# A fused attention and mixture-of-experts kernel: fp16 halves in the attention projections, a plain recurrent state, another order on VectorE

## The chip, the cores and the metric

The kernel runs on one core of one Trainium2 chip. Its time is the device time of one execution in microseconds (us); over several runs the median is taken. The profile is that of one execution.

## What is computed

One decoder layer on 4,096 tokens (4 sequences of 1,024) of 256 features. The layer norm of x feeds two branches, gated linear attention with a dense MLP, and a mixture of 8 experts of which each token takes 2, and both are added to x. The attention, cut to what matters here:

```python
def _rms(x, w):
    return x * jax.lax.rsqrt(jnp.mean(x * x, axis=-1, keepdims=True) + EPS) * w
h = _rms(x, attn_norm_w)
q, k, v = (h @ Wq, h @ Wk, h @ Wv)
glog = jax.nn.log_sigmoid(h @ Wgk1 @ Wgk2 + bgk2) / 16.0
b = jnp.cumsum(g, axis=3)                      # g: glog in chunks of 64 tokens, 4 heads
qe = q * jnp.exp(b) * scale
A = jnp.where(mask, jnp.einsum('bhncd,bhnsd->bhncs', qe, k * jnp.exp(-b)), 0.0)
o_intra = jnp.einsum('bhncs,bhnsd->bhncd', A, v)
def step(S, xs):                               # one chunk after the other
    qe_c, k_c, v_c, b_c = xs
    blast = b_c[:, :, -1, :]
    o_inter = jnp.einsum('bhcd,bhde->bhce', qe_c, S)
    kd = k_c * jnp.exp(blast[:, :, None, :] - b_c)
    return S * jnp.exp(blast)[..., None] + jnp.einsum('bhcd,bhce->bhde', kd, v_c), o_inter
g_out = h @ Wg
o = _rms(o_intra + o_inter, gnorm_w) * (g_out * jax.nn.sigmoid(g_out))
x2 = o @ Wo + x
scores = xn @ w_router.T                       # the experts' router, from the same rows
```

## The kernel before

**Stages.** The attention takes the 32 tiles of 128 tokens one after the other (some 0 to 315 us of the span). Behind it run 16 units of 256 tokens of the dense MLP and 40 units of gathered tokens of the experts (`step`); these stages are not touched. While the attention runs, the weights of the MLP (expert 0) are staged and split too, with `amax_up`, `amax_dn`, `scale_up`, `lo_up` and others between the first tiles.

**Order.** Nothing is scheduled by a program: each engine has its own `body(h, q, i)`, written out by hand, and runs it in that order; semaphores join the engines. Pass i of `body` holds five tiles at once: the layer norm of tile i, the rows and transposes of i-1 (`l`), the projections and gates of i-2 (`a`), the scores and the recurrent state of i-3 (`b`), the output norm of i-4 (`c`), the second residual of i-5 (`d`). Passes 0 to 7 are written out; passes 8 to 31 are three rounds of a hardware loop over 8 passes.

**A pass on TensorE** (lines 1247 to 1322): transpose of `ke` (L1257); the projections qk, 18 matmuls of 128 columns for gate, q and k and 6 for the router (`three`, L1237 to L1239, into bank 1); the scores of tile b (L1276), its state updates (L1283); the transposes of `xr` (L1290); the projections vg, 6 matmuls of 512 columns (into bank 2); the transposes of `og` (L1302); the output of tile b, first its part from the state (L1309), then that within the chunk (L1314); the output projection wo (`three`, bank 7). `three(out, hi, lo, whi, wlo)` multiplies two numbers that are each split in a high and a low part, as hi times whi, hi times wlo and lo times whi; the parts are of the 4-byte type fp32r here, and of fp16 in the later stages.

**A pass on VectorE** (lines 909 to 1020) has 26 instructions: `ss`, `rh`, `xr`, `x2`, `xn`, `gs`, `og1`, `s2e`, `st`, `sbd` (first chunk), `mv`, `at`, `tst`, `sbd` (second chunk), two `ve`, `mu`, `scores`, `tst`, `fac`, `gl`, `bs`, `ol_`, `xl`, `qe`, `ke`. The profile prints `x2` as x, `og1` as og, `ol_` as ogT_l. `sbd` is the recurrent state (128 rows: 4 heads of 32; 64 columns), scaled and spread into a block-diagonal 128x256 with the mask `hmask`, so that one matmul serves the 4 heads.

**ScalarE** makes in turn `ken`, `sq2`, `au`, `e1`, `le`, `xh`, `v_sb`, `oh_`, `eg`, `gs1`, `eb`, `enb`, `sq`, `n_sb`, `sig`. **GpSimd** makes `rhp`, `r2`, `og`, `b_sb`, `sd`, `xs` and `qbd` (the masked queries, 128x4x128, for the scores).

**Start.** SyncE's queue first loads the rows of tiles 0 and 1 and the attention's weights, then those of expert 0 (`weights(0)`); the rows of tile t+2 are loaded in pass t. VectorE scales the weights, ScalarE rounds them to `w1h`, VectorE takes the rest as `w1l`, and only then `body` begins; after pass 1 `amax_up(0)` waits for expert 0's weights.

## Time and profile before

| what | us |
|---|---|
| median of 3 runs (lowest, highest) | 1003.7 (1000.7, 1004.96) |
| the profiled execution, its time | 1002.88 |
| its span, first to last instruction | 1001.1 |
| TensorE busy in the span | 900.6 (90%) |
| VectorE busy | 649.2 (65%) |
| ScalarE busy | 532.6 (53%) |
| GpSimd busy | 520.2 (52%) |
| granted TensorE clock, mean | 0.967 of full |

The span is the time from the first to the last instruction; the execution's time has 1.8 us around it. An engine's busy share is a mean over stages that differ: VectorE is busy nearly all the time in the attention and little in the experts' stage.

### The profile page before, as it was taken

What the parts mean: (1) busy time and instruction counts of PE and PEld (TensorE: products, weight loads), DVE (VectorE), ACT (ScalarE), POOL (GpSimd) and SP (SyncE); (2) the same over time, 40 slices, a digit from 0 to 9 for tenths busy, and PEclk for the clock granted to TensorE, in tenths of its full rate; (3) what the DMA queues carried; (4) which work ended last, traced back from release to release, by engine and by line L of the source; (5) the groups of instructions that cost most, each with busy time, mean ns of one, the idle gap of its engine ahead of it and who ended that gap; (6) DMA issues with size and microseconds to landing.
All of it is one profiled execution on the core that took longest, in us unless ns stands there. A gap on an engine that the chain in (4) does not pass through costs nothing.

```text
span 1001.1 us, 26789 instructions
## 1 busy us (share of the span) xinstructions
PE 900.6 (90%) x8289; PEld 760.9 (76%) x8290; DVE 649.2 (65%) x1586; ACT 532.6 (53%) x1192; POOL 520.2 (52%) x677
## 2 busy tenths in 40 slices
...
GB/s 147 52 114 73 65 66 64 63 61 64 171 43 32 113 30 92 85 122 132 134 121 46 44 49 47 47 47 42 41 50 45 47 46 41 42 44 44 25 19 1
DMA packets 64127, 65.37 MB, mean 65 GB/s; under 512 B 18736, under 2 KB 59216, under 8 KB 64048
## 3 DMA queue, kind: packets, MB, share of 16 engines
...
q10 hardware_dynamic: 704, 0.79, 0.2%
q14 instruction: 37, 0.30, 0.1%
...
## 4 chain that ended last, share of the span: by engine, by line
PE 52%; DVE 16%; issue 16%; DMA 7%; POOL 4%; ACT 2%; SPq 1%; DVEq 1%; POOLq 0%; ACTq 0%
PE bank L1237 16%; PE bank L1239 15%; PE bank L1238 15%; DMA xg<-rows 5%; PE bank L1396 2%; DMA xin<-in_x 2%; DVE pm L860 1%; PE bank L1445 1%; PE bank L1444 1%; DVE ss L918 1%; DVE x L932 1%; DVE ogT_l L1005 1%; DVE st L956 1%; POOL rhp L497 1%; DVE hid L1146 1%
## 5 line engine op out<-in xcount | busy, mean ns | idle before, releaser
L1237 PE MATMUL bank<-xT_h,wall 128*128 128x256 f16 (+1 forms) x1232 | 331.3, 269 | 14.0 <-DVE hid L1146 12.4
L1239 PE MATMUL bank<-xT_h,wall 128*128 128x256 f16 (+1 forms) x1232 | 331.0, 269 | 0.0
L1238 PE MATMUL bank<-xT_l,wall 128*128 128x256 f16 (+1 forms) x1232 | 329.7, 268 | 0.0
L1237 PEld LDWEIGHTS bank<-xT_h,wall 128*128 (+1 forms) x1232 | 121.9, 99 | 33.8 <-DVE hid L1146 13.3
L1146 DVE SCALAR_TENSOR_TENSOR hid<-bank,usc,sg 128x512 f32<-128x512 f32 (+1 forms) x112 | 79.2, 707 | 99.3 <-PE bank L1239 95.4
L1237 PE MATMUL bank<-wall,hT_h 128*128 (+1 forms) x515 | 140.4, 273 | 1.8 <-DVE hT_h L1130 1.6
L1238 PE MATMUL bank<-wall,hT_h 128*128 (+1 forms) x515 | 140.4, 273 | 0.0
L1239 PE MATMUL bank<-wall,hT_l 128*128 (+1 forms) x515 | 140.4, 273 | 0.0
L1239 PEld LDWEIGHTS bank<-xT_h,wall 128*128 (+1 forms) x1232 | 121.9, 99 | 18.1 <-issue 0.7
L1238 PEld LDWEIGHTS bank<-xT_l,wall 128*128 (+1 forms) x1232 | 122.4, 99 | 13.4
L614 POOL DMA_INDIRECT out_x<-yo,ids x71 | 114.2, 1609 | 27.8 <-issue 26.0
L788 ACT ACTIVATE sg<-bank,usc 128x512 f32<-128x512 f32 (+1 forms) x112 | 73.2, 653 | 92.5 <-PE bank L1239 88.6
L1135 DVE SCALAR_TENSOR_TENSOR xT_l<-bank,xT_h 128x512 f16<-128x512 f32 (+1 forms) x56 | 36.3, 648 | 127.4 <-ACT xT_h L778 127.3
L577 POOL COPY usc<-ext 128x2 f32 (+1 forms) x56 | 22.2, 397 | 170.8 <-DVE hid L1152 170.5
L761 ACT ACTIVATE hT_h<-hid 128x512 f16<-128x512 f32 (+1 forms) x168 | 99.2, 591 | 16.7 <-DVE hid L1146 12.5
L773 ACT ACTIVATE yo<-bank,ysc 128x256 f32<-128x256 f32 x103 | 43.4, 467 | 94.3 <-PE bank L1445 91.2
L624 POOL DMA_INDIRECT meta<-pairs,slot_i x64 | 72.4, 1131 | 28.6 <-issue 19.2
L580 POOL DMA_INDIRECT xg<-rows,idg x71 | 72.5, 1021 | 23.7 <-issue 23.7
L1126 DVE TENSOR_TENSOR hT_l<-hid,hT_h 128x512 f16<-128x512 f32 (+1 forms) x112 | 71.5, 639 | 0.0
L1149 DVE SCALAR_TENSOR_TENSOR hid<-bank,usc,sg 64x256 f32<-64x256 f32 (+1 forms) x56 | 26.3, 470 | 59.6 <-ACT sg L792 58.5
L790 ACT ACTIVATE sg<-bank,usc 64x256 f32<-64x256 f32 (+1 forms) x56 | 25.2, 450 | 69.1 <-PE bank L1239 68.9
L497 POOL TENSOR_TENSOR rhp<-rh,half 128x4 f32<-128x4 f32 x32 | 35.2, 1101 | 44.8 <-DVE rh L921 42.3
...
## 6 DMA issues: line engine op xcount, KB each, us to landing
...
```

Of the source, the lines that this page charges most:

```text
L497: g.tensor_tensor(rhp[:], rh[:], half[:], ALU.pow).then_inc(sem("rhp_ready"), 1)
L580: g.indirect_dma_start(out=xg[:, x_.q, a, :], out_offset=None, in_=rows, in_offset=bass.IndirectOffsetOnAxis(ap=idg[:, x_.q, a:a + 1], axi ...
L614: g.indirect_dma_start(out=out, out_offset=bass.IndirectOffsetOnAxis(ap=ids[:, w.q, a:a + 1], axis=0), in_=yo[:, w.q, a, :], in_offset=Non ...
L624: g.indirect_dma_start(out=meta, out_offset=bass.IndirectOffsetOnAxis(ap=slot_i[:, m_, k:k + 1], axis=0), in_=pairs[:, m_, k, :], in_offse ...
L761: s.activation(hT_h[:, m_.q, 2 * n:2 * n + 2, 0:w], hid[:, g_, 0:2 * w].rearrange("p (c n) -> p c n", c=2), ACT.Copy).then_inc(sem("hth_re ...
L773: s.activation(yo[:, y.q, a, :], bank[5 + y.q][:, a * D:(a + 1) * D], ACT.Copy, scale=ysc[:, y.q, a:a + 1]).then_inc(sem("y_ready"), 1)
L788: s.activation(sg[:, g_, 0:2 * w], gb[:, 0:2 * w], ACT.Silu, scale=usc[:, m_.q, 0:1]).then_inc(sem("sg_ready"), 1)
L1126: v.tensor_tensor(hT_l[:, m_.q, 2 * n:2 * n + 2, 0:w], hid[:, g_, 0:2 * w].rearrange("p (c n) -> p c n", c=2), hT_h[:, m_.q, 2 * n:2 * n + ...
L1146: v.scalar_tensor_tensor(hid[:, g_, 0:2 * w], vb[:, 0:2 * w], usc[:, m_.q, 1:2], sg[:, g_, 0:2 * w], ALU.mult, ALU.mult).then_inc(sem("h_r ...
L1237: m.matmul(outp, hi, whi, start=first, stop=False, skip_group_check=True)
L1238: m.matmul(outp, hi, wlo, start=False, stop=False, skip_group_check=True)
L1239: return m.matmul(outp, lo, whi, start=False, stop=last, skip_group_check=True)
```

## The change

It does four things. **The projections qk and vg** (and the router) take fp16 halves: the rows x times 1024 as `xh` and `xl`, the weights as `w1h` and `w1l`, each of three groups of columns (`SECT`) scaled by 8192 over its largest magnitude. The largest magnitudes are found at the start: VectorE reduces, TensorE spreads over the partitions, VectorE reduces and makes the factors `fw3`, `ew3`, `bgs`, `qsc`, `neg`; the inverse factors are applied where bank 1 and bank 2 are read. The output projection keeps fp32r, under the names `woh` and `wol`. **The recurrent state** is kept plain: `sts`, 128x64 per chunk, takes the place of `sbd`, and the output's part from the state is 4 matmuls for each chunk, one for each head, of the masked queries `qbd` with `sts`; `qe` no longer waits for `o_done`, `qbd` does in place of `a_done`. **VectorE's order** changes inside a pass, and passes 0 and 1 stand apart: pass 0 goes ahead of the weights' scaling, pass 1 behind the factors and ahead of the `w1l`; `amax_up(0)` moves behind pass 2. **The loads** of the rows of tiles 2 and 3 go ahead of `weights(0)` on SyncE's queue. One memset of GpSimd that was there twice is gone.

```diff
...
+        SECT = ((0, P), (P, 3 * P + 2 * DV), (3 * P + 2 * DV, 3 * P + 2 * DV + E))
...
-        w1h = over("w1h", [P, KD, NC1], F32R)
-        w1l = over("w1l", [P, KD, NC1], F32R)
+        w1h = over("w1h", [P, KD, CO], F16)
+        w1l = over("w1l", [P, KD, CO], F16)
+        woh = over("woh", [P, KD, D], F32R)
+        wol = over("wol", [P, KD, D], F32R)
...
-        xh = over("xh", [P, 2, KD, P], F32R)
-        xl = over("xl", [P, 2, KD, P], F32R)
+        xh = over("xh", [P, 2, KD, P], F16)
+        xl = over("xl", [P, 2, KD, P], F16)
...
-        sbd = over("sbd", [P, 2, NH, dv])
+        sts = over("sts", [P, 2, dv])
...
+            load(Tile(0, 2))
+            load(Tile(0, 3))
             weights(0)
...
-                if i + 2 < NT:
+                if 2 <= i and i + 2 < NT:
                     load(t.back(-2))
...
-                    wait(pool, sem("a_done"), a.i - 1)
+                    wait(pool, sem("o_done"), a.i - 1)
                     g.tensor_tensor(qbd[:, a.q % 2, :, :], rep(qe[:, a.q % 2, :], 1, NH), rep(hmask[:], 2, P), ALU.mult).then_inc(sem("qbd_ready"), 1)
...
-            for k in range(KD):
-                act.wait_ge(sem("w1_scaled"), k + 1)
-                s.activation(w1h[:, k, :], w1r[:, k, :], ACT.Copy).then_inc(sem("w1_hi"), 1)
+            act.wait_ge(sem("fw_ready"), 1)
+            for g_, (c0, c1) in enumerate(SECT):
+                s.activation(w1h[:, :, c0:c1], w1r[:, :, c0:c1], ACT.Copy, scale=fw3[:, g_:g_ + 1]).then_inc(sem("w1_hi"), 1)
+            act.wait_ge(sem("wo_scaled"), KD)
+            s.activation(woh[:], w1r[:, :, CO:NC1], ACT.Copy).then_inc(sem("wo_hi"), 1)
...
-                    s.activation(au[:], bank[1][:, 0:P], ACT.Abs, bias=bgk[:]).then_inc(sem("au_ready"), 1)
+                    if i == 2:
+                        act.wait_ge(sem("sc_cols"), 3)
+                    s.activation(au[:], bank[1][:, 0:P], ACT.Abs, bias=bgk[:], scale=ew3[:, 0:1]).then_inc(sem("au_ready"), 1)
...
-                    s.activation(xh[:, lp].rearrange("p k n -> p (k n)"), bank[0][:, 0:D], ACT.Copy).then_inc(sem("xh_ready"), 1)
+                    s.activation(xh[:, lp].rearrange("p k n -> p (k n)"), bank[0][:, 0:D], ACT.Copy, scale=XS).then_inc(sem("xh_ready"), 1)
...
-                    s.activation(v_sb[:, ap, :], bank[2][:, 0:DV], ACT.Copy).then_inc(sem("v_ready"), 1)
+                    s.activation(v_sb[:, ap, :], bank[2][:, 0:DV], ACT.Copy, scale=ew3[:, 1:2]).then_inc(sem("v_ready"), 1)
...
-                    s.activation(eg[:], bank[2][:, DV:2 * DV], ACT.Exp, scale=-1.0).then_inc(sem("eg_ready"), 1)
+                    s.activation(eg[:], bank[2][:, DV:2 * DV], ACT.Exp, scale=neg[:]).then_inc(sem("eg_ready"), 1)
...
-                    v.tensor_tensor(gs[:, bp, :], bank[2][:, DV:2 * DV], sig[:], ALU.mult).then_inc(sem("gs_ready"), 1)
+                    v.scalar_tensor_tensor(gs[:, bp, :], bank[2][:, DV:2 * DV], ew3[:, 1:2], sig[:], ALU.mult, ALU.mult).then_inc(sem("gs_ready"), 1)
...
-                    v.scalar_tensor_tensor(sbd[:, 0], rep(tst[:], 1, NH), fac[:], rep(hmask[:], 2, dv), ALU.mult, ALU.mult).then_inc(n, 1)
...
+                    v.tensor_scalar(sts[:, 0, :], tst[:], fac[:], None, ALU.mult).then_inc(n, 1)
...
-                    v.scalar_tensor_tensor(sbd[:, 1], rep(tst[:], 1, NH), eb[:, bp, CH - 1:CH], rep(hmask[:], 2, dv), ALU.mult, ALU.mult).then_inc(n, 1)
...
+                    v.tensor_scalar(sts[:, 1, :], tst[:], eb[:, bp, CH - 1:CH], None, ALU.mult).then_inc(n, 1)
...
+                    v.tensor_scalar(scores[:, bass.ds(a.i, 1), :].rearrange("p o e -> p (o e)"), bank[1][:, 3 * P:3 * P + E], ew3[:, 2:3], None, ALU.mult).then_inc(sem("sc_ready"), 1)
...
-                    v.tensor_tensor(gl[:], mu[:], le[:], ALU.subtract).then_inc(sem("gl_ready"), 1)
+                    v.scalar_tensor_tensor(gl[:], mu[:], ew3[:, 0:1], le[:], ALU.mult, ALU.subtract).then_inc(sem("gl_ready"), 1)
...
-                    v.tensor_tensor(xl[:, lp].rearrange("p k n -> p (k n)"), bank[0][:, 0:D],
-                                    xh[:, lp].rearrange("p k n -> p (k n)").bitcast(F32), ALU.subtract).then_inc(sem("xl_ready"), 1)
+                    v.scalar_tensor_tensor(xl[:, lp].rearrange("p k n -> p (k n)"), bank[0][:, 0:D], XS,
+                                           xh[:, lp].rearrange("p k n -> p (k n)"), ALU.mult, ALU.subtract).then_inc(sem("xl_ready"), 1)
...
-                    v.scalar_tensor_tensor(qe[:, ap, :], bank[1][:, P:2 * P], QSCALE, eb[:, ap, :], ALU.mult, ALU.mult).then_inc(sem("qe_ready"), 1)
+                    v.scalar_tensor_tensor(qe[:, ap, :], bank[1][:, P:2 * P], qsc[:], eb[:, ap, :], ALU.mult, ALU.mult).then_inc(sem("qe_ready"), 1)
...
-                    v.tensor_tensor(ke[:, ap, :], bank[1][:, 2 * P:3 * P], enb[:], ALU.mult).then_inc(sem("ke_ready"), 1)
-            for i in range(2 * U):
+                    v.scalar_tensor_tensor(ke[:, ap, :], bank[1][:, 2 * P:3 * P], ew3[:, 1:2], enb[:], ALU.mult, ALU.mult).then_inc(sem("ke_ready"), 1)
+            body(0, 0, 0)
+            dve.wait_ge(wsem, 16 * 12)
+            dve.wait_ge(sem("gk_done"), 2)
...
+            for g_, (c0, c1) in enumerate(SECT):
+                v.tensor_reduce(pw[:, g_, :], w1r[:, :, c0:c1], AX, ALU.max, apply_absolute_value=True).then_inc(sem("pw_steps"), 1)
...
+            dve.wait_ge(sem("pw_steps"), 3)
+            v.tensor_reduce(pw3[:], pw[:], AX, ALU.max).then_inc(sem("pw_ready"), 1)
...
+            dve.wait_ge(sem("pw_all"), 1)
+            v.tensor_reduce(am3[:], bank[1][:, 0:3 * P].rearrange("p (g n) -> p g n", g=3), AX, ALU.max).then_inc(sem("aw_steps"), 1)
+            dve.wait_ge(sem("aw_steps"), 1)
+            v.tensor_scalar(ag3[:], am3[:], TINY, None, ALU.max).then_inc(sem("aw_steps"), 1)
+            dve.wait_ge(sem("aw_steps"), 2)
+            v.reciprocal(ia3[:], ag3[:]).then_inc(sem("aw_steps"), 1)
+            v.tensor_scalar(ew3[:], ag3[:], 1.0 / (WS * XS), None, ALU.mult).then_inc(sem("aw_steps"), 1)
+            dve.wait_ge(sem("aw_steps"), 4)
+            v.tensor_scalar(fw3[:], ia3[:], WS, None, ALU.mult).then_inc(sem("fw_ready"), 1)
+            v.tensor_scalar(bgs[:], ia3[:, 0:1], bgk[:], WS * XS, ALU.mult, ALU.mult).then_inc(sem("sc_cols"), 1)
+            v.tensor_scalar(qsc[:], ew3[:, 1:2], QSCALE, None, ALU.mult).then_inc(sem("sc_cols"), 1)
+            v.tensor_scalar(neg[:], ew3[:, 1:2], -1.0, None, ALU.mult).then_inc(sem("sc_cols"), 1)
+            dve.wait_ge(sem("cst"), NCST)
+            body(0, 1, 1)
+            dve.wait_ge(sem("fw_ready"), 1)
+            for g_, (c0, c1) in enumerate(SECT):
+                dve.wait_ge(sem("w1_hi"), g_ + 1)
+                v.scalar_tensor_tensor(w1l[:, :, c0:c1], w1r[:, :, c0:c1], fw3[:, g_:g_ + 1], w1h[:, :, c0:c1], ALU.mult, ALU.subtract).then_inc(sem("w1_lo"), 1)
+            dve.wait_ge(sem("wo_hi"), 1)
+            v.tensor_tensor(wol[:], w1r[:, :, CO:NC1], woh[:].bitcast(F32), ALU.subtract).then_inc(sem("wo_lo"), 1)
...
-                if i == 1:
+                if i == 2:
                     amax_up(0, 0)
-                if i == 2:
                     amax_dn(0)
...
+            pe.wait_ge(sem("pw_ready"), 1)
+            for g_ in range(3):
+                ins = m.matmul(bank[1][:, g_ * P:(g_ + 1) * P], pw3[:, g_:g_ + 1].to_broadcast([P, P]), ident[:], start=True, stop=True)
+            ins.then_inc(sem("pw_all"), 1)
...
-                        m.matmul(bank[5][c_ * CH:(c_ + 1) * CH, 0:DV], qe[:, bp, c_ * CH:(c_ + 1) * CH], sbd[:, c_].rearrange("p h e -> p (h e)"),
-                                 start=True, stop=False, skip_group_check=True)
+                        t_ = slice(c_ * CH, (c_ + 1) * CH)
+                        for n in range(NH):
+                            m.matmul(bank[5][t_, n * dv:(n + 1) * dv], qbd[:, bp, n, t_], sts[:, c_, :], start=n == 0, stop=False, skip_group_check=True)
...
-                        ins = three(bank[7][:, 0:D], oh_[:, k, :], ol_[:, k, :], w1h[:, k, CO:NC1], w1l[:, k, CO:NC1], k == 0, k == KD - 1)
+                        ins = three(bank[7][:, 0:D], oh_[:, k, :], ol_[:, k, :], woh[:, k, :], wol[:, k, :], k == 0, k == KD - 1)
...
```

VectorE, the top of a pass in the loop, before and then after:

```order
L918 TENSOR_REDUCE ss<-sq 128x4
L921 TENSOR_SCALAR rh<-ss 128x4
L924 REGISTER_ALU
L49 REGISTER_ALU x2
L927 TENSOR_SCALAR xr<-xin,mv,sd 128x256
```

```order
L917 TENSOR_REDUCE ss<-sq 128x4
L920 REGISTER_ALU
L49 REGISTER_ALU x2
L923 TENSOR_SCALAR xr<-xin,mv,sd 128x256
L927 TENSOR_SCALAR rh<-ss 128x4
```

The rows `xr` of the next tile now stand between `ss` and `rh`.

VectorE further down in the same pass, before and then after (`st` and `mv` are the layer norm's statistics, `at` the masked scores, `tst` the running state, `s2e` a norm):

```order
L950 TENSOR_SCALAR s2e<-s_106 128x1
L955 ISA
L956 BN_STATS st<-xin 128x6
L959 ISA
L49 REGISTER_ALU
L965 SCALAR_TENSOR_TENSOR sbd<-tst,fac,hmask 128x256
L967 BN_AGGR mv<-st 128x2
L972 TENSOR_TENSOR at<-bank,bmask 128x256
L975 REGISTER_ALU
L976 SCALAR_TENSOR_TENSOR tst<-tst,fac,bank 128x64
L978 REGISTER_ALU
L979 SCALAR_TENSOR_TENSOR sbd<-tst,eb,hmask 128x256
```

```order
L962 TENSOR_SCALAR s2e<-s_118 128x1
L964 ISA
L969 TENSOR_TENSOR at<-bank,bmask 128x256
L971 BN_AGGR mv<-st 128x2
L974 REGISTER_ALU
L975 SCALAR_TENSOR_TENSOR tst<-tst,fac,bank 128x64
L978 REGISTER_ALU
L982 TENSOR_SCALAR mu<-bank,bgs 128x128
L984 REGISTER_ALU
L986 TENSOR_SCALAR ve<-mv 128x1
L988 REGISTER_ALU
L989 TENSOR_SCALAR sts<-tst,eb 128x64
```

The statistics `st` have moved up, ahead of `og1`, so they are not among the rows after; `mv` stands behind `at`, and `mu` and one `ve` stand ahead of the second `sts`. `fac` (L1003) has moved from ahead of `gl` to behind it.

TensorE, the transposes of `og`, the output of tile b and the start of wo, before and then after:

```order
L1302 MATMUL bank<-ident,og 128x128 x2
L1309 MATMUL bank<-sbd,qe 64x256 x2
L1314 MATMUL bank<-v_sb,at 64x64 x8
L1237 MATMUL bank<-w1h,ogT_h 128x256
```

```order
L1351 MATMUL bank<-ident,og 128x128 x2
L1360 MATMUL bank<-sts,qbd 64x64 x8
L1364 MATMUL bank<-v_sb,at 64x64 x8
L1281 MATMUL bank<-woh,ogT_h 128x256
```

In place of 2 matmuls of 256 columns there are 8 of 64 columns, the 4 heads of one chunk in a row, each with its own weights from `qbd`.

## Rows read from the trace of the kernel before

**Rows 1.** Windows, 160 to 300 us: us, busy PE, PEld, DVE, ACT, POOL; clock, DMA share, GB/s.
```profile
160.00:300.00 140.00, 132.82 (x1368) 106.13 (x1367) 131.00 (x432) 88.58 (x283) 94.44 (x116) 1.00 0.25 79
```

**Rows 2.** Timeline of VectorE, one steady tile: start us, us, engine line op out<-in.
```profile
203.77 0.40 DVE L918 TENSOR_REDUCE ss<-sq 128x4 f32<-128x256 f32 x1
204.21 0.59 DVE L921 TENSOR_SCALAR rh<-ss 128x4 f32<-128x4 f32 x1
...
206.53 0.42 DVE L956 BATCH_NORM_STATS2 st<-xin 128x6 f32<-128x256 f32 x1
207.08 0.48 DVE L965 SCALAR_TENSOR_TENSOR sbd<-tst,fac,hmask 128x256 f32<-128x256 f32 x1
...
208.34 0.79 DVE L979 SCALAR_TENSOR_TENSOR sbd<-tst,eb,hmask 128x256 f32<-128x256 f32 x1
...
210.08 0.94 DVE L1002 TENSOR_TENSOR_SCAN bs<-smask,gl 128x128 f32<-128x128 f32 x1
...
211.59 0.28 DVE L1017 SCALAR_TENSOR_TENSOR qe<-bank,eb 128x128 f32<-128x128 f32 x1
...
211.98 0.40 DVE L918 TENSOR_REDUCE ss<-sq 128x4 f32<-128x256 f32 x1
```

**Rows 3.** Timeline of GpSimd, the same tile.
```profile
208.11 0.73 POOL L513 TENSOR_TENSOR b_sb<-x,xs 128x256 f32<-128x256 f32 x1
```

**Rows 4.** Timeline of VectorE, the tile after a loop jump.
```profile
155.77 0.17 DVE L921 TENSOR_SCALAR rh<-ss 128x4 f32<-128x4 f32 x1
...
161.43 0.43 DVE L1002 TENSOR_TENSOR_SCAN bs<-smask,gl 128x128 f32<-128x128 f32 x1
```

**Rows 5.** Timeline of TensorE, the same tile; in brackets its wait and the releaser.
```profile
204.11 0.30 PE L1237 MATMUL bank<-xh,w1h 128*128 128x128 f32 x1
...
206.85 0.65 PE L1276 MATMUL bank<-qbd,ke 128*64 128x256 f32 x4
...
209.79 0.65 PE L1309 MATMUL bank<-sbd,qe 128*64 128x256 f32 x4
...
210.37 0.68 PE L1314 MATMUL bank<-v_sb,at 64*64 64x64 f32 x16
...
211.39 0.39 PE L1237 MATMUL bank<-w1h,ogT_h 128*128 128x256 f32 x1 [0.34 <-DVE ogT_l L1005]
```

**Rows 6.** Groups by line and form, 160 to 300 us: xcount | busy us, mean ns | idle before.
```profile
L1309 PEld LDWEIGHTS bank<-sbd,qe 128*64 128x64 f32 x68 | 3.4, 134 | 4.0 <-DVE tst L994 1.8 <-DVE sbd L979 1.5 <-issue 0.5
```

**Rows 7.** Timeline of TensorE in the expert stage, fp16 weights, 128 columns moving.
```profile
929.97 0.23 PE L1237 MATMUL bank<-xT_h,wall 128*128 128x128 f16 x1
...
932.88 0.23 PE L1237 MATMUL bank<-xT_h,wall 128*128 128x128 f16 x1
```

**Rows 8.** Timeline of ScalarE, the steady tile of rows 2.
```profile
209.68 0.38 ACT L705 ACTIVATE v_sb<-bank 128x256 f32<-128x256 f32 x1 [1.03 <-PE bank L1239]
...
211.13 0.31 ACT L720 ACTIVATE eb<-bs 128x128 f32<-128x128 f32 x1
```

**Rows 9.** Groups by line and form, whole span; columns as in rows 6.
```profile
L773 ACT ACTIVATE yo<-bank,ysc 128x256 f32<-128x256 f32 x103 | 43.4, 467 | 94.3 <-PE bank L1445 91.2 <-remote 3.1
...
L989 DVE TENSOR_SCALAR mu<-bank,bgk 128x128 f32<-128x128 f32 x32 | 10.8, 337 | 0.0
```

**Rows 10.** Timeline of VectorE, start-up: columns as in rows 2.
```profile
11.09 0.35 DVE L846 TENSOR_SCALAR w1r<-w1r,gnw_sb 128x256 f32<-128x256 f32 x1
...
23.67 3.09 DVE L860 TENSOR_REDUCE pm<-stage_u 128x2 f32<-128x2816 f32 x1 [4.18 <-DMA stage_u<-in_wup]
...
30.70 0.43 DVE L956 BATCH_NORM_STATS2 st<-xin 128x6 f32<-128x256 f32 x1 [2.92 <-DMA xin<-in_x]
...
39.43 0.43 DVE L972 TENSOR_TENSOR at<-bank,bmask 128x256 f32<-128x256 f32 x1 [2.27 <-PE bank L1276]
```

**Rows 11.** Timeline of VectorE: first instruction of passes 8 and 32.
```profile
86.94 0.41 DVE L918 TENSOR_REDUCE ss<-sq 128x4 f32<-128x256 f32 x1
...
287.59 0.40 DVE L918 TENSOR_REDUCE ss<-sq 128x4 f32<-128x256 f32 x1
```

More of the change, by code:

```diff
@@ L918, in body @@
                     v.tensor_reduce(ss[:], sq[:].rearrange("p (h e) -> p h e", h=NH), AX, ALU.add).then_inc(sem("ss_ready"), 1)
-                    dve.wait_ge(sem("ss_ready"), c.i + 1)
-                    wait(dve, sem("rhp_ready"), c.i)
-                    v.tensor_scalar(rh[:], ss[:], 1.0 / dv, 1e-6, ALU.mult, ALU.add).then_inc(sem("rh_ready"), 1)
                 if 0 <= i - 1 < NT:
@@ L927, in body @@
                     v.tensor_scalar(xr[:, lp, :], xin[:, l.q, :], mv[:, lp, 0:1], sd[:, lp, 1:2], ALU.subtract, ALU.mult).then_inc(sem("xr_ready"), 1)
+                if C and part in (None, 0):
+                    dve.wait_ge(sem("ss_ready"), c.i + 1)
+                    wait(dve, sem("rhp_ready"), c.i)
+                    v.tensor_scalar(rh[:], ss[:], 1.0 / dv, 1e-6, ALU.mult, ALU.add).then_inc(sem("rh_ready"), 1)
                 if 0 <= i - 5 < NT and part in (None, 0):
@@ L946, in body @@
                                     rep(rhp[:], 2, dv), ALU.mult).then_inc(sem("og1_ready"), 1)
+                if B:
+                    n = sem("st_steps")
+                    wait(dve, sem("o_done"), b.i)
+                    wait(dve, n, 5 * b.i)
+                    v.tensor_scalar(sts[:, 0, :], tst[:], fac[:], None, ALU.mult).then_inc(n, 1)
                 if 0 <= i - 5 < NT and part in (None, i - NT - 3):
@@ L976, in body @@
                     v.scalar_tensor_tensor(tst[:], tst[:], fac[:], bank[4][:, 0:dv], ALU.mult, ALU.add).then_inc(n, 1)
[L977 to L979 removed]
+                if A:
+                    dve.wait_ge(sem("qk_done"), a.i + 1)
+                    dve.wait_ge(sem("au_ready"), a.i + 1)
+                    if i == 2:
+                        dve.wait_ge(sem("sc_cols"), 3)
+                    v.tensor_scalar(mu[:], bank[1][:, 0:P], bgs[:], 0.0, ALU.add, ALU.min).then_inc(sem("mu_ready"), 1)
                 if S:
```

76 lines of the change are left out of this document (40 added, 36 removed).

## The prediction

> **What bounds the kernel now.** I read the windows by stage first, to find where an engine has no air, then VectorE's timeline of one tile beside those of TensorE and ScalarE, then the waits at the start. The attention's loop is the stage that the change touches. Between 160 and 300 us VectorE is busy 131.0 of 140 us and TensorE 132.8, at the full granted clock and a DMA share of 0.25 [rows 1]: two engines are nearly full, and neither transfers nor the clock decide. A tile takes 211.98 - 203.77 = 8.21 us [rows 2], and 24 of the 32 tiles lie in the loop; passes 8 to 31 take 287.59 - 86.94 = 200.65 us [rows 11], which is 24 times 8.21 and some 3.6 us at the turns of the loop. From `ss` to `ss` VectorE starts one instruction behind the other. Three cycles run through each tile, and all are almost equally long:
>
> - VectorE by itself: 8.21 us, without slack.
> - TensorE by itself: it waits only at wo, 0.34 us, for `ol_` [rows 5]. So it works 7.87 us.
> - Across the engines: `ke`, its transpose, qk, the scores, vg, then on ScalarE `v_sb` to `eb`, then `qe` and `ke` again. `eb` ends at 211.13 + 0.31 = 211.44 and `qe` starts at 211.59 [rows 2, 8], so this cycle is at most 0.15 us shorter: about 8.06.
>
> A gain in one cycle alone would therefore bring next to nothing; the new tile is as long as the longest of the three after the change.
>
> **VectorE's cycle.** `st` starts at 206.53 and lasts 0.42, and the first `sbd` starts only 0.13 after its end [rows 2], because what follows waits for `st`'s result; that wait goes, since `og1`, `sts` and `s2e` now lie between: -0.15. The first `sbd` lasts 0.48 [rows 2]. A `sts` of 64 columns with one scalar column was never run here; the nearest rows are the 256-column scaling at 0.35 [rows 10] above and a 4-column `rh` at 0.17 below [rows 4]. I take 0.25, nearer the small one: -0.23. The second `sbd` takes 0.79 where it runs beside GpSimd's `b_sb` [rows 2, 3], so `sts` saves 0.44 to 0.54 if it finds GpSimd idle, and about 0.15 if it has to sit the addition out. `rh` takes 0.59 here and 0.17 where nothing runs beside it [rows 2, 4]; with `xr` ahead of it, that stall is filled with work: -0.3. On the other side five operations (`gs`, `scores`, `gl`, `qe`, `ke`) get a scalar column: `mu`, 128 columns of PSUM with such a column, takes 0.34 and `qe`, without, 0.28 [rows 2, 9], so +0.06 each, +0.3. `xl` keeps its size. Sum, with the small value for the second `sts`: 8.21 - 0.15 - 0.23 - 0.15 - 0.3 + 0.3 = 7.68 with all other stalls as now, and about 7.2 if the scan `bs` (0.94 here, 0.43 without company [rows 2, 4]) gets out of GpSimd's way.
>
> The stretched instructions all have GpSimd streaming beside them, and `rh` shows that a one-tensor operation of four columns is held too. The Trainium skill says the same as a rule (GPSIMD Engine Reference, § 1. Specifications): GpSimd's way into SBUF is shared with VectorE, and VectorE's instructions in a 2-port mode or with two SBUF inputs contend with it. By its page VectorE: DVE Perf Modes, § The perf-mode tier table, an fp32 `tensor_scalar` in SBUF is such a 2-port one. By that rule `sts` stays exposed like `sbd`, which speaks against the larger of the two savings; that is the first rival.
>
> **TensorE's cycle.** qk and the router are 24 matmuls with 128-column weights, and take 206.85 - 204.11 = 2.74 us, 0.114 each [rows 5]. In the expert stage the same pattern in fp16, two products on one weight and one on another, runs 33 matmuls in 932.88 - 929.97 = 2.91 us, 0.088 each [rows 7]: -0.63. vg has 512 columns moving, and no row has that in fp16; by the 128-column price the bounds are 0 and -0.15 (6 times 0.026), and I take -0.05, near 0 because four times as many columns stream on each weight. Against this stands the output's part from the state. It takes 0.58 us now (209.79 to 210.37), as 4 instructions [rows 5]; it becomes 16 instructions of 64 columns, each with a new weight of 64 columns. The neighbour within the chunk, 16 instructions with weights of 64x64 and 64 columns moving, takes about 0.6 [rows 5], so the lower bound is +0. The upper one is all weight loads in a row: 16 times 0.134 [rows 6] is 2.14, +1.56. The neighbour's instructions change the 64 output rows each time and the new ones every eighth time; I take 16 times 0.06 = 1.0, nearer to the neighbour, which has the same count and columns: +0.4. Sum: 7.87 - 0.63 - 0.05 + 0.4 = 7.6. `wo` waits for `ol_` no longer, since the longer output part covers `oh_`.
>
> **The cycle across the engines.** It holds qk and vg, but not the output: -0.68. `qe` and `ke` add 0.12. On ScalarE `v_sb` and `eg` get a scalar column; `yo`, of the same size out of PSUM with such a column, takes 0.467 against 0.38 for `v_sb` [rows 8, 9], +0.08 each, +0.16. Sum: 8.06 - 0.68 + 0.28 = 7.66. `qbd` waits for `o_done` of a tile whose output ended a pass earlier, so for nothing.
>
> The longest gives **7.7 us a tile** in place of 8.21, with 0.04 for three that never line up: 24 times 0.51 = **-12.2 us**.
>
> **The start.** VectorE now waits 4.18 us for expert 0's weights and 2.92 for the rows of tile 2 [rows 10]. Both go: the rows are loaded ahead, the reduction moves behind pass 2. In their place comes work that was not there: three reductions over 1808 columns of weights (about 2.0 us, by the 3.09 for 2816 columns [rows 10]), spreading and six small steps (about 2 us), and ScalarE's rounding, which waits for all of it; so qk of the first tile starts some 3.5 us later, and VectorE then waits for it in pass 2. I put the start of pass 3 at 1 us later than now. There `at` no longer waits 2.27 us for the scores [rows 10], since TensorE has done them during the reductions. Passes 5 and 6 lie on VectorE and save 0.5 each, passes 4 and 7 0.2 each. Together -1.3 - 1.0 - 0.4, say **-3** (0 to -7). The two loads pulled ahead on SyncE's queue delay expert 0's weights by their own length, which the move of the reduction covers; without that cover it would be a wait in pass 2.
>
> **Behind the loop** passes 32 and 33 have the same VectorE steps, **-0.8**. The later stages keep all their instructions, and their loads are released by progress, not by time, so they follow.
>
> **Sum.** 1002.88 - 12.2 - 3 - 0.8 = 986.9 us for the profiled execution. Its time lies 0.8 below the median of the runs, so the median is about 987.7; I say **987**. Unknown costs: 7.2 to 8.1 us a tile (-24 to -3), the start 0 to -7.
>
> **Rivals.**
>
> 1. *GpSimd keeps what VectorE saves.* `sts` waits for `b_sb` or `og`, `rh` and `xr` both wait for `qbd`, the scan for `xs`: 8.21 - 0.15 - 0.23 - 0.15 + 0.3 = 7.98 a tile, -5.5, with -2.5 elsewhere 995. For it: three of 26 instructions are stretched now, 0.31 + 0.42 + 0.51 = 1.2 us a tile [rows 2, 4]. Against it: `xr` has two scalar columns and no second tensor, and the order moves the stretched ones to other places.
> 2. *The output's 16 small matmuls become the bound: slower.* Where their weight loads are not hidden, TensorE's tile is 7.87 - 0.68 + 1.56 = 8.75, +0.54 a tile, +13, with -3 from the start 1013 (7.19 is 7.87 - 0.68). It decides from the point where the part costs 8.21 - 7.19 + 0.58 = 1.6 us, 0.1 us per instruction. For it: a new weight for each 64 columns, four heads in a row onto the same 64 output rows. Against it: the loads of the state's update and of the output within the chunk, as many, stay hidden [rows 5].
> 3. *What the loop gains is lost in front of it or behind it.* The longer chain to the first qk holds all passes up to 4, +5, while the loop gains only the -5.5 of rival 1: about 1002, no change.
>
> **How the numbers follow.** Forecast 0.66, rival 1 0.14, rival 2 0.11, rival 3 0.09. Within 0.5% (about what a measurement of this kernel can tell from no change) is 998.7 to 1008.7. Faster: the forecast and rival 1 but for a little, 0.79; the same 0.09; slower 0.12. The range reaches from 972 (7.2 us a tile, -5 at the start) to 1001 and leaves out rival 2 and the outermost gains.
>
> **What would show it.** In the profile after: a tile of 7.5 to 7.9 us from `ss` to `ss`; `sts` at 0.25, or 0.5 and more if rival 1 holds; 24 qk matmuls in some 2.1 us; the output's part at 1.0 us, over 1.6 if rival 2 holds; `qe` waiting for `eb`, or TensorE without a wait at wo; pass 8 beginning at 83 to 85 us; and the stretch behind pass 32 as long as now. The forecast is wrong if one of the three cycles kept its length, above all the one across the engines, whose ScalarE part only grows.

## The result and the profile after

The changed kernel takes 972.1 us (median of 4 runs, 970.9 to 973.3) where the kernel before, beside it on the same chip, takes 1004.3: a ratio of 0.967 (0.963 to 0.971), -32 us where -16.7 was forecast (1003.7 to 987). The profiled execution took 970.87 us, with a span of 969.0 and a mean granted clock of 0.970 of full.

VectorE's timeline at the starts of passes 4, 8, 32 and 35 (start us, us, engine line op out<-in) splits the change by stage; `ss` starts each pass:

```profile
44.04 0.41 DVE L917 TENSOR_REDUCE ss<-sq 128x4 f32<-128x256 f32 x1
...
79.38 0.41 DVE L917 TENSOR_REDUCE ss<-sq 128x4 f32<-128x256 f32 x1
...
256.60 0.41 DVE L917 TENSOR_REDUCE ss<-sq 128x4 f32<-128x256 f32 x1
...
304.49 0.42 DVE L917 TENSOR_REDUCE ss<-sq 128x4 f32<-128x256 f32 x1
```

| stretch | before | after | change | forecast |
|---|---|---|---|---|
| up to pass 8 [rows 11] | 86.94 | 79.38 | -7.6 | -3 |
| passes 8 to 31 [rows 11] | 200.65 | 177.22 | -23.4 | -12.2 |
| pass 32 to the end of the span | 713.5 | 712.4 | -1.1 | -0.8 |

A steady tile takes 7.12 us in place of 8.21 ([rows 2]; the tile below, 220.18 - 213.07, is one of 7.11). The windows in the loop, columns as in [rows 1], show VectorE at 19.54 of 20 us, where the same window before has 19.28, and TensorE with gaps:

```profile
160.00:180.00 20.00, 19.07 (x256) 13.54 (x252) 19.54 (x75) 15.47 (x49) 14.85 (x20) 1.00 0.24 79
```

VectorE, one steady tile, the instructions that the prediction spoke of:

```profile
213.07 0.41 DVE L917 TENSOR_REDUCE ss<-sq 128x4 f32<-128x256 f32 x1
213.39 0.77 DVE L923 TENSOR_SCALAR xr<-xin,mv,sd 128x256 f32<-128x256 f32 x1
214.08 0.16 DVE L927 TENSOR_SCALAR rh<-ss 128x4 f32<-128x4 f32 x1
...
215.98 0.24 DVE L958 TENSOR_SCALAR sts<-tst,fac 128x64 f32<-128x64 f32 x1
...
217.11 0.54 DVE L989 TENSOR_SCALAR sts<-tst,eb 128x64 f32<-128x64 f32 x1
...
217.96 0.47 DVE L1001 SCALAR_TENSOR_TENSOR gl<-mu,ew,le 128x128 f32<-128x128 f32 x1
218.35 0.15 DVE L1003 TENSOR_TENSOR fac<-eb,keep 128x1 f32<-128x1 f32 x1
218.47 0.42 DVE L1007 TENSOR_TENSOR_SCAN bs<-smask,gl 128x128 f32<-128x128 f32 x1
...
219.12 0.41 DVE L1015 SCALAR_TENSOR_TENSOR xl<-bank,xh 128x256 f16<-128x256 f32 x1
219.65 0.35 DVE L1021 SCALAR_TENSOR_TENSOR qe<-bank,qsc,eb 128x128 f32<-128x128 f32 x1
...
220.18 0.41 DVE L917 TENSOR_REDUCE ss<-sq 128x4 f32<-128x256 f32 x1
```

`rh` takes 0.16 and the scan `bs` 0.42, where they took 0.59 and 0.94. In their place `xr` is stretched to 0.77 and the second `sts` to 0.54, beside these two of GpSimd (and `gl` to 0.47, 0.34 in o_fp16 below):

```profile
212.97 1.04 POOL L542 TENSOR_TENSOR qbd<-qe,hmask 128x512 f32<-128x512 f32 x1 [0.39 <-DVE qe L1021]
...
216.88 0.72 POOL L521 TENSOR_TENSOR og<-og,gs 128x256 f32<-128x256 f32 x1
```

TensorE in the same tile: `ke`'s transpose, the first and the last of the 18 qk matmuls, the first and the last of the router, then the scores, which stand behind them:

```profile
213.28 0.32 PE L1304 MATMUL bank<-ident,ke 128*128 128x128 f32 x1
213.44 0.22 PE L1281 MATMUL bank<-xh,w1h 128*128 128x128 f16 x1
...
214.40 0.22 PE L1283 MATMUL bank<-xh,w1l 128*128 128x128 f16 x1
214.45 0.17 PE L1281 MATMUL bank<-w1h,xh 128*128 128x8 f16 x1
...
214.58 0.17 PE L1283 MATMUL bank<-w1h,xl 128*128 128x8 f16 x1
214.68 0.65 PE L1325 MATMUL bank<-qbd,ke 128*64 128x256 f32 x4
```

The 24 matmuls take 214.68 - 213.44 = 1.24 us, where they took 2.74 [rows 5]: 0.056 for each one of 128 columns and 0.025 for each of the router's, and some 0.08 more until the scores start. The waits of TensorE, 130 to 256 us (engine line <- releaser: us in total, times, longest us), now name GpSimd, at the transposes of `og`; at wo it waits no more:

```profile
PE bank L1351 <- POOL og L521: 5.1, 14, 0.7
PE bank L1339 <- DVE xr L923: 1.9, 2, 1.1
```

### The profile page after: what moved, and what is told of

Read it like the earlier page. It is cut to its first block, busy times and chain, and to the rows that moved or that the text cites. A ratio compares the mean times of both kernels' runs of the same rounds, so it can differ in the third digit from the quotient of the medians.

```text
span 969.0 us, 27564 instructions
## 1 busy us (share of the span) xinstructions
PE 859.4 (89%) x8679; PEld 711.2 (73%) x8680; DVE 628.3 (65%) x1600; ACT 540.1 (56%) x1194; POOL 509.8 (53%) x676
## 4 chain that ended last, share of the span: by engine, by line
PE 51%; issue 18%; POOL 11%; DVE 7%; DMA 6%; ACT 3%; SPq 1%; POOLq 0%; DVEq 0%; ACTq 0%
PE bank L1281 16%; PE bank L1283 15%; PE bank L1282 15%; DMA xg<-rows 5%; POOL rhp L511 3%; PE bank L1448 2%; POOL qbd L542 2%; POOL og L521 2%; POOL xs L537 2%; DVE pm L859 2%; PE bank L1497 1%; PE bank L1496 1%; POOL b_sb L527 1%; DVE hid L1190 1%; ACT wall L679 1%
## 5 line engine op out<-in xcount | busy, mean ns | idle before, releaser
L594 POOL DMA_INDIRECT xg<-rows,idg x71 | 72.7, 1024 | 23.9 <-issue 23.9
L511 POOL TENSOR_TENSOR rhp<-rh,half 128x4 f32<-128x4 f32 x32 | 32.6, 1020 | 51.1 <-DVE rh L927 51.0
```

The lines of the kernel that those rows point to most:

```text
L511: g.tensor_tensor(rhp[:], rh[:], half[:], ALU.pow).then_inc(sem("rhp_ready"), 1)
L594: g.indirect_dma_start(out=xg[:, x_.q, a, :], out_offset=None, in_=rows, in_offset=bass.IndirectOffsetOnAxis(ap=idg[:, x_.q, a:a + 1], axi ...
```

## The experiments

The tile is the steady distance from `ss` to `ss` in each run's own trace, and pass 35's start says how long the attention took in it. The kernel before ran at 1004 to 1023 us on the chips of these runs, so times are compared as ratios to it on the same chip; where a forecast was written in us, it is read against 1004.

| kernel | tile us | start of pass 35, us | ratio to before (95%) |
|---|---|---|---|
| before | 8.21 | 335.75 | 1 |
| changed | 7.12 | 304.49 | 0.967 (0.963 to 0.971) |
| u_fp32r: without fp16 | 8.32 | 337.01 | 1.001 (0.998 to 1.003) |
| u_sbd: without the plain state | 7.35 | 309.30 | 0.971 (0.968 to 0.975) |
| u_order: without the order | 7.89 | 325.33 | 0.984 (0.981 to 0.987) |
| u_start: without the new start | 7.12 | 305.85 | 0.966 (0.961 to 0.970) |
| o_fp16: fp16 alone | 8.33 | 337.50 | 0.999 (0.996 to 1.002) |
| o_state: plain state alone | 8.32 | 341.16 | 0.999 (0.996 to 1.001) |
| o_order: order alone | 8.32 | 342.81 | 1.003 (1.000 to 1.006) |
| x_pe: 0.34 us more on TensorE | 7.12 | 317.47 | 0.973 (0.967 to 0.979) |
| i_og: `og` earlier on GpSimd | 6.73 | 295.25 | 0.960 (0.957 to 0.964) |
| i_xr: `xr` away from `qbd` | 7.03 | 305.48 | 0.972 (0.969 to 0.975) |
| i_both | 6.73 | 294.96 | 0.962 (0.959 to 0.964) |

### Each part undone

```diff
-        xh = over("xh", [P, 2, KD, P], F16)
+        xh = over("xh", [P, 2, KD, P], F32R)
```

(and so `xl`, `w1h`, `w1l`)

> The changed kernel with one part undone: xh, xl, w1h and w1l are fp32r again, the scaling, the plain state, the order and the start stay. Theory A (the mis-sized term is the price of the 24 qk and router matmuls: 0.056 and 0.025 us in place of 0.114 each; TensorE and the cycle across the engines were the limit, and VectorE was freed enough by the rest): TensorE gets back 24 x 0.062 = 1.5 us and 0.12 at vg on some 6.8 us of its own, so a tile of 8.2 to 8.4 us and 998 to 1003 us. Rival B (VectorE's own cycle was the limit, and the new order and the plain state brought the gain): the tile stays at 7.1 to 7.5 us, 972 to 982 us.

The tile is as theory A said, 8.32 us, and the whole gain is gone though the plain state and the order are in; the time, 1.001 of 1004, lies just above its range. Windows of this run, columns as before, then the end of a tile on ScalarE, VectorE and TensorE:

```profile
184.00:200.00 16.00, 15.94 (x185) 13.44 (x184) 13.49 (x52) 10.71 (x33) 10.26 (x14) 1.00 0.20 66
```

```profile
194.76 0.29 ACT L738 ACTIVATE eb<-bs 128x128 f32<-128x128 f32 x1
...
195.09 0.35 DVE L1021 SCALAR_TENSOR_TENSOR qe<-bank,qsc,eb 128x128 f32<-128x128 f32 x1 [0.35 <-ACT eb L738]
...
195.36 0.34 DVE L1024 SCALAR_TENSOR_TENSOR ke<-bank,ew,enb 128x128 f32<-128x128 f32 x1
...
195.40 0.28 PE L1282 MATMUL bank<-wol,ogT_h 128*128 128x256 f32 x1
...
195.52 0.28 PE L1283 MATMUL bank<-woh,ogT_l 128*128 128x256 f32 x1
...
195.84 0.33 PE L1304 MATMUL bank<-ident,ke 128*128 128x128 f32 x1
```

The window shows TensorE busy 15.94 of 16 us, but 8.32 isn't its own time. The matmuls of wo start 0.12 apart and are each drawn 0.28 long; behind the last of them 0.32 pass until the transpose of `ke`, where the kernel before has 0.12. The transpose starts 0.14 behind the end of `ke`, in every steady tile, and `qe` 0.04 behind the end of `eb`. So the cycle across the engines sets this tile, and TensorE has about 0.2 us of air, which the drawn lengths hide. The output's part from the state takes 0.90 here, where it took 0.58 [rows 5]: the 16 small matmuls cost 0.32.

```diff
-                    v.tensor_scalar(sts[:, 0, :], tst[:], fac[:], None, ALU.mult).then_inc(n, 1)
+                    v.scalar_tensor_tensor(sbd[:, 0], rep(tst[:], 1, NH), fac[:], rep(hmask[:], 2, dv), ALU.mult, ALU.mult).then_inc(n, 1)
```

(the second `sts`, the two matmuls of [rows 5] and the waits of `qe` and `qbd` likewise)

> The changed kernel with one part undone: the state is spread into sbd again, 2 matmuls of 256 columns per tile in place of 8 of 64, qe waits for o_done again and qbd for a_done. Theory A (after the change VectorE is the fullest engine, 6.9 of 7.12 us a tile): two sbd cost 0.23 and 0.2 to 0.5 more than two sts, TensorE gives back 0.3; a tile of 7.5 to 7.8 us, 981 to 988 us. Rival B (TensorE's 16 small matmuls stand on the path): the tile gets no longer, or shorter by up to 0.3 us, 965 to 973 us.

7.35 lies just under theory A's range; rival B, by which the tile gets no longer, is out by the tile (the intervals of the two times overlap). Beside the two other parts the plain state is worth 0.23 us a tile.

The third puts the lines of VectorE's pass back into the old sequence; two of the moves:

```diff
+                    v.tensor_scalar(rh[:], ss[:], 1.0 / dv, 1e-6, ALU.mult, ALU.add).then_inc(sem("rh_ready"), 1)
                     v.tensor_scalar(xr[:, lp, :], xin[:, l.q, :], mv[:, lp, 0:1], sd[:, lp, 1:2], ALU.subtract, ALU.mult).then_inc(sem("xr_ready"), 1)
-                    v.tensor_scalar(rh[:], ss[:], 1.0 / dv, 1e-6, ALU.mult, ALU.add).then_inc(sem("rh_ready"), 1)
...
+                    v.tensor_tensor(fac[:], eb[:, bp, P - 1:P], keep[:, bass.ds(b.i + 1, 1)], ALU.mult).then_inc(n, 1)
                     v.scalar_tensor_tensor(gl[:], mu[:], ew3[:, 0:1], le[:], ALU.mult, ALU.subtract).then_inc(sem("gl_ready"), 1)
-                    v.tensor_tensor(fac[:], eb[:, bp, P - 1:P], keep[:, bass.ds(b.i + 1, 1)], ALU.mult).then_inc(n, 1)
```

> The changed kernel with one part undone: VectorE's order inside a pass is the old one (rh ahead of xr, st behind s2e, mv ahead of at, the second sts right behind the first tst, mu behind both ve, fac ahead of gl); the start stays new. Theory A (VectorE is nearly full, so its stalls count): the wait behind st 0.15, rh beside qbd 0.4, the scan beside xs 0.5 come back; a tile of 7.6 to 8.1 us, 984 to 996 us. Rival B (the matmuls' price alone made the gain): the tile stays at 7.1 to 7.3 us, 972 to 977 us.

Theory A holds at 7.89. VectorE's timeline shows where:

```profile
188.97 0.53 DVE L921 TENSOR_SCALAR rh<-ss 128x4 f32<-128x4 f32 x1
...
191.30 0.42 DVE L956 BATCH_NORM_STATS2 st<-xin 128x6 f32<-128x256 f32 x1
191.85 0.26 DVE L963 TENSOR_SCALAR sts<-tst,fac 128x64 f32<-128x64 f32 x1
...
192.72 0.72 DVE L977 TENSOR_SCALAR sts<-tst,eb 128x64 f32<-128x64 f32 x1
...
194.51 0.83 DVE L1006 TENSOR_TENSOR_SCAN bs<-smask,gl 128x128 f32<-128x128 f32 x1
```

`rh`, the gap behind `st`, the second `sts` and the scan are stretched as before, `xr` is back at 0.40: 0.53 - 0.16, 0.13, 0.72 - 0.54 and 0.83 - 0.42 make +1.1, less 0.37 at `xr`; the tile is 0.77 longer. This is a rough sum, as the wait at `qe` and `gl` change too.

```diff
-            load(Tile(0, 2))
-            load(Tile(0, 3))
...
-            for i in range(2, 2 * U):
+            for i in range(2 * U):
                 body(i // U, i % U, i)
-                if i == 2:
+                if i == 1:
                     amax_up(0, 0)
```

> The changed kernel with one part undone: the rows of tiles 2 and 3 are loaded in passes 0 and 1 behind expert 0's weights again, passes 0 and 1 of VectorE stand behind the weights' scaling and rounding, and the reduction for expert 0 stands behind pass 1. Theory A (the start's gain of 7.6 us up to pass 8 comes for about half from these moves, the rest from the shorter passes 3 to 7): 975 to 978 us, the tile unchanged at 7.12. Rival B (the moves carry all of it and hide the added reductions as well): 979 to 983 us. Rival C (the shorter passes carry all of it): 971 to 974 us.

Rival C fits best: the ratio is that of the changed kernel, and pass 8 starts at 79.7 us against 79.4. No wait of VectorE for expert 0's weights or for the rows of tile 2 comes back in this trace [rows 10], since the longer front with its reductions covers both loads. That is one trace each, and the interval of the ratio is some 9 us wide. When expert 0's weights land differs from run to run: VectorE waits for them, with the new start, 0 us in the changed kernel's trace, 1.05 to 1.86 in those of i_xr, i_og, i_both and o_fp16, and 4.30 in that of x_pe.

### Each part alone

These are pairs of the edits above: o_fp16 takes those of u_sbd and u_order, o_order those of u_fp32r and u_sbd, o_state those of u_fp32r and u_order. All three keep the new start and the scaling.

> One part of the change alone: the fp16 projections with their scaling, and the new start; the state is sbd again and VectorE's order inside a pass is the old one. Theory A (two limits: VectorE alone needs 7.9 us a tile in the old order with sts, and 0.23 more with sbd, whatever the matmuls cost): a tile of 8.1 to 8.4 us, 995 to 1004 us where the kernel before has 1004. Rival B (the cheap matmuls are enough by themselves): a tile of 7.1 to 7.6 us, 972 to 984 us.

> One part of the change alone: VectorE's new order, with the new start; the projections are fp32r (scaled), the state is sbd. Theory A (with fp32r TensorE needs 8.32 - 0.45 = 7.87 us a tile, the cycle across the engines 8.06 + 0.28 = 8.34 with its scalar columns): a tile of 7.9 to 8.35 us, 994 to 1004 us where the kernel before has 1004. Rival B (the order alone is enough): 7.3 to 7.6 us, 977 to 984 us.

> One part of the change alone: the plain state, with the new start; the projections are fp32r (scaled), VectorE's order inside a pass is the old one. Theory A (TensorE is full at 8.32 us a tile, as where only the fp16 halves were undone): 8.3 to 8.4 us, 1000 to 1006 us where the kernel before has 1004. Rival B (the spreading of the state was the limit): 7.7 to 7.9 us, 986 to 992 us.

The tiles are those of theory A in all three: each part alone, with the scaling that all three keep, brings nothing, and the order alone at 1.003 is perhaps a little slower, just above its range in time. What sets the tile differs. Windows of o_fp16, then of o_state, show VectorE full in one (15.46 of 16, and not one wait of it in the loop but at the jumps) and TensorE busy 15.93 in the other:

```profile
185.00:201.00 16.00, 13.35 (x163) 8.57 (x162) 15.46 (x49) 11.77 (x36) 11.13 (x14) 1.00 0.20 66
```

```profile
184.00:200.00 16.00, 15.93 (x183) 13.30 (x182) 14.50 (x52) 10.83 (x34) 10.34 (x15) 1.00 0.17 56
```

But in o_state too, as in u_fp32r, `qe` starts 0.04 behind `eb`, the transpose of `ke` 0.14 behind `ke`, and 0.32 lie between it and the last matmul of wo: the tile is theory A's, its reason is not, since the cycle across the engines sets it and not TensorE. In o_order the same cycle shows openly, as neither engine is full; VectorE waits for `eb` and TensorE for `ke` (waits, 130 to 256 us, of VectorE and of TensorE; the first row names no releaser, and what `at` reads are the scores from TensorE):

```profile
DVE at L969 <- issue: 5.9, 13, 0.8
...
DVE qe L1022 <- ACT eb L738: 3.6, 12, 0.4
...
PE bank L1305 <- DVE ke L1025: 4.3, 14, 0.4
```

So of the three cycles that the prediction set side by side two hold a tile at 8.3 us: VectorE's and the one across the engines. TensorE by itself is shown as the limit in none of these runs. Both cycles are a little longer here than in the kernel before (8.21 and about 8.06), because the scaling's columns stay in; so a part alone, without the scaling, might have gained a little, which no run shows.

### What a matmul costs in the expert stage

The forecast took 0.088 us for an fp16 matmul from [rows 7]. TensorE's queue there, as the program lists it, has rows that the timeline doesn't show, two to every three matmuls; they set the address of weights that a register chooses:

```
L1281 ISA
L1281 MATMUL bank<-xT_h,wall 128x128
L1282 MATMUL bank<-xT_l,wall 128x128
L1283 ISA
L1283 MATMUL bank<-xT_h,wall 128x128
```

```diff
-                    ru = pe.value_load(etab[0:1, bass.ds(first_tile(m_) - NT, 1)], min_val=0, max_val=R - 1)
+                    ru = 2
```

> The changed kernel, but the up projection of every unit of gathered tokens reads the weights of one fixed expert: the choice of the expert is left out there. The projections' matmuls then stand on TensorE's queue without the instructions that set an address from a register, of which there were two to every three matmuls. Theory A (the 0.088 us taken from that stage holds the address instructions: the starts there lie 0.06, 0.06 and 0.12 us apart): 128-column fp16 matmuls start 0.056 to 0.065 us apart in that stage too. Rival B (the fp16 matmul costs 0.088 there for another reason, its data or its banks): 0.085 to 0.09 us as before. The whole time may fall by up to 35 units x 84 matmuls x 0.028 us = 80 us if nothing else holds the stage, and not at all if something does.

TensorE's timeline in the expert stage, first of the changed kernel, then of p_const:

```profile
899.55 0.23 PE L1281 MATMUL bank<-xT_h,wall 128*128 128x128 f16 x1
899.61 0.22 PE L1282 MATMUL bank<-xT_l,wall 128*128 128x128 f16 x1
899.67 0.23 PE L1283 MATMUL bank<-xT_h,wall 128*128 128x128 f16 x1
```

```profile
879.98 0.22 PE L1281 MATMUL bank<-xT_h,wall 128*128 128x128 f16 x1
880.04 0.22 PE L1282 MATMUL bank<-xT_l,wall 128*128 128x128 f16 x1
880.10 0.22 PE L1283 MATMUL bank<-xT_h,wall 128*128 128x128 f16 x1
880.15 0.22 PE L1281 MATMUL bank<-xT_h,wall 128*128 128x128 f16 x1
```

Theory A: without the address instructions the matmuls of that stage too start 0.056 us apart, and the one run took 945.5 us against 1007.6 of the kernel before on that chip, where the changed kernel's ratio would give 975. The 0.088 was a matmul plus its share of two address instructions.

### What bounds the kernel now

```diff
+                        if f == 2:
+                            for k in range(KD):
+                                three(bank[1][:, w], w1h[:, k, w], w1l[:, k, w], xh[:, ap, k, :], xl[:, ap, k, :], k == 0, k == KD - 1)
```

> The changed kernel with 6 matmuls more: the projection k is made twice in a row, 6 x 0.056 = 0.34 us more on TensorE and in the cycle across the engines. Theory A (after the change VectorE, with the wait of some 0.2 us for eb behind GpSimd's og, sets the tile; TensorE has about 0.3 us of air at the transposes of og): the tile stays at 7.1 to 7.25 us, 972 to 975 us. Rival B (TensorE or its part of the cycle across the engines still sets it): 7.4 to 7.5 us, 980 to 983 us.

Theory A for the tile: 7.12 as without it, with TensorE now shown busy 15.98 of 16 us. The margin is small, as the cycle across the engines comes to 6.73 + 0.34 = 7.07 by the next runs. The time came out higher than A said. Pass 4 starts 4 us later in this run's trace, because VectorE waits for expert 0's weights, which it doesn't in the changed kernel's:

```profile
34.96 3.09 DVE L859 TENSOR_REDUCE pm<-stage_u 128x2 f32<-128x2816 f32 x1 [4.30 <-DMA stage_u<-in_wup]
```

Some 9 us more lie in single passes in the loop, at its jumps above all, where engines wait on `issue`. Whether the 6 further matmuls per pass or that chip brought these, the run doesn't tell.

```diff
-                    g.tensor_tensor(r2[:, d.q % 2:d.q % 2 + 1], s2e[:, d.q % 2:d.q % 2 + 1], half[:, 0:1], ALU.pow).then_inc(sem("r2_ready"), 1)
                     g.tensor_tensor(og[:, c.q % 2, :], og1[:], gs[:, c.q % 2, :], ALU.mult).then_inc(sem("og_ready"), 1)
+                    g.tensor_tensor(r2[:, d.q % 2:d.q % 2 + 1], s2e[:, d.q % 2:d.q % 2 + 1], half[:, 0:1], ALU.pow).then_inc(sem("r2_ready"), 1)
```

(each with its waits)

> The changed kernel with one swap on GpSimd: og ahead of r2. Theory A (qe waits about 0.2 us a tile for eb, because eb stands on ScalarE behind the transposes of og, and og on GpSimd behind r2, 0.55 us): og, the transposes and eb come earlier, the wait at qe goes, a tile of 6.9 to 7.05 us, 2 to 5 us less than the changed kernel. Rival B (VectorE's own instructions fill the whole 7.12 us, the wait at qe is only the shadow of that): the tile stays at 7.1 us.

In i_xr and i_both VectorE's pass begins in another order; its instructions by name:

```diff
 ss
+x2
+gs
+rh
 xr
-rh
-x2
 xn
-gs
```

> The changed kernel with x2 and gs ahead of rh and xr on VectorE, so that qbd on GpSimd (1.04 us) runs beside instructions that read PSUM and no longer beside xr. Theory A (VectorE and the way over rh, rhp, og, the transposes and eb to qe are equally long): xr takes 0.40 in place of 0.77, but rh starts where it does now and so does eb, qe then waits 0.5 us: a tile of 7.0 to 7.15 us, the time of the changed kernel within 3 us. Rival B (VectorE alone is the limit): a tile of 6.7 to 6.85 us, 6 to 10 us less.

> Both swaps in one kernel, and the first sts ahead of og1 on VectorE (so that og on GpSimd doesn't run beside it). Theory A (two limits of equal length, both shortened): a tile of 6.7 to 6.9 us, then TensorE is full at 6.76 by itself; 6 to 10 us less than the changed kernel. Rival B (VectorE's stalls only move to other instructions): a tile of 7.0 to 7.1 us, 0 to 3 us less.

The swap on GpSimd alone takes 0.39 us off the tile, more than theory A had, since `og` also leaves the second `sts` alone (0.24 in place of 0.54). The swap on VectorE alone gives 7.03, as A said. Windows of i_og show TensorE without a gap, and i_both stops at the same 6.73; the rows below the window are the end of a tile of i_og:

```profile
165.00:185.00 20.00, 20.00 (x279) 14.85 (x277) 19.80 (x78) 16.15 (x52) 16.17 (x21) 1.00 0.24 79
```

```profile
169.75 0.30 ACT L738 ACTIVATE eb<-bs 128x128 f32<-128x128 f32 x1
...
170.09 0.35 DVE L1021 SCALAR_TENSOR_TENSOR qe<-bank,qsc,eb 128x128 f32<-128x128 f32 x1
...
170.35 0.34 DVE L1024 SCALAR_TENSOR_TENSOR ke<-bank,ew,enb 128x128 f32<-128x128 f32 x1
...
170.56 0.28 PE L1283 MATMUL bank<-woh,ogT_l 128*128 128x256 f32 x1
...
170.83 0.32 PE L1304 MATMUL bank<-ident,ke 128*128 128x128 f32 x1
```

As in u_fp32r, `qe` follows `eb` by 0.04, the transpose follows `ke` by 0.14, and 0.27 lie between it and the last matmul of wo. So 6.73 is again the cycle across the engines, now with fp16 matmuls, and TensorE alone needs about 0.15 less, some 6.6.

i_og is faster than the kernel before, at 0.960, and its attention is 9.2 us shorter than that of the changed kernel. The two were not timed on one chip, and their intervals just touch.

## Why the prediction came out as it did

The direction was right, and in the main the mechanism too: cycles of nearly equal length, which the change shortens all at once. The size forecast was about half of what came. Of the 16 us by which the profiled execution fell further, 11.2 lie in the loop and 4.6 in front of it.

- **TensorE's cycle, the failed step: "the same pattern in fp16 ... 33 matmuls in 2.91 us, 0.088 each: -0.63".** The 24 matmuls save 1.50 (2.74 - 1.24). The mean over [rows 7] spread address instructions over the matmuls; starts within one triple stand 0.06 apart, and the first two of each would have given the price. The router's 6, of 8 columns, cost 0.025 each, and I had given them the price of 128. Of vg, 6 x (0.235 - 0.215) = 0.12 was saved against 0.05. The output's part took 0.90 (1.0 forecast), +0.32 (+0.4). So TensorE needs about 6.6, by i_og, where the sum had 7.6. The same mis-sized term stands in the cycle across the engines.
- **VectorE's cycle, the second failed step: "7.68 with all other stalls as now, and about 7.2 if the scan gets out of GpSimd's way".** The sum took the first, the chip the second. Read from the runs with VectorE full: the scaling +0.12 (8.33 - 8.21), in which the five scalar columns are some +0.3 as forecast (0.06 to 0.07 each by the rows, `gs` 0.48 for 0.41) and other stalls gave back some 0.2; the plain state -0.44 (8.33 - 7.89, forecast -0.38), the order -0.77 (7.89 - 7.12, which has some 0.2 of waiting in it; forecast -0.45). What the order brought beyond the forecast is the scan: it runs beside `sd` of GpSimd now and is over before `xs` starts, 0.42 in place of 0.94. The order of the 26 instructions was known, and so was GpSimd's; their clash could have been set out in time rather than taken over.
- **The cycle across the engines.** With fp32r its length is 8.32 in u_fp32r, o_state and o_order, against 8.06 + 0.28 = 8.34 by the forecast's columns. With the true matmuls it falls by 1.6, not 0.68: 6.73 in i_og and i_both, where the sum had 7.66.
- **All errors were needed.** Had VectorE stayed at 7.68, cheaper matmuls alone would have left the tile at 7.7; had TensorE and the cycle across stayed at 7.6, VectorE's 7.12 would have too. The three sums erred to the same side.
- **What sets 7.12 is a cycle that I hadn't named**, some 0.2 us longer than VectorE itself: `qe`, `qbd` on GpSimd, which holds `xr`, VectorE's instructions up to `s2e`, `r2` and `og` on GpSimd, the transposes, `ogT_h`, `eg`, `gs1` and `eb` on ScalarE, and `qe` again. `qe` waits some 0.2 us for `eb`; i_xr, which shortens VectorE but little of this way (`og1` there waits for `rhp`), gains 0.09, and i_og, which shortens this way and takes `og` off the second `sts`, 0.39.
- **The start, -7.6 for -3.** Pass 3 starts 1.0 us later, as forecast (36.12 against 35.15), and `at` has no wait; pass 3 became 3.1 us shorter, 0.8 more than that wait. But the largest miss is pass 4. It lost 3.0 us where I gave it 0.2: before, it held waits of 1.31 for `ogT_h`, 0.41 for the scores and 0.18 for the state, and a scan of 0.93, none of which I had read. Passes 5 and 6 gave 1.0 each for 0.5. By u_start's one trace the moves of loads and reductions carry only 0.3 us of this up to pass 8, and the shorter passes the rest; the waits for expert 0's weights, 0 to 4.3 us, blur that figure. They also show that the move of the reduction doesn't cover this load in every run.
- **Behind the loop** -1.1 for -0.8, as said.
- **Rival 1** (GpSimd keeps the savings) holds in part: the second `sts` sits at 0.54 beside `og`, 0.24 where nothing runs beside it. By the Trainium skill (GPSIMD Engine Reference, § 1. Specifications) GpSimd contends with VectorE for SBUF where VectorE runs a 2-port mode. The trace agrees: 0.54 against 0.24. I had argued against the rival that `xr`, with two scalar columns and no second tensor, would get by: it takes 0.77 beside `qbd`. But the stalls that moved are smaller than those that went. **Rival 2** (the output's 16 matmuls) is out, as the part takes 0.90 where it needed 1.6, **rival 3** by the start's and the loop's gains.
- **The range.** Its lower end is a slip: 7.2 us a tile and -5 at the start make some 974, and 972 needs -7 there.
